# First attention of a four-layer block: another unit for the normalised input, the QKV products and the first two turns

## The diff under test

Only the table of the first attention (`WHEN[0]`) is changed. For groups 2 and 3, `stats` and `var` are one unit sooner, `xh` is one unit sooner, and the projections of the four sequences stand in units 3, 4, 4, 5 in place of 2, 3, 4, 5. For groups 1, 2 and 3 the turns and copies of the first two sequences are one unit later (the last copy of the second sequence stays in unit 12). `FIRST` overrides all of these for group 0, and `SECOND` overrides the statistics, the input and the projections for group 1. No instruction is added or removed, and the second attention's table is the same.

```diff
-        WHEN = ({"stats": -5, "var": -5, "xh": -3, "xt": -1, "project": (2, 3, 4, 5), "lo": (2, 3, 4, 5),
-                 "turn": (6, 10, 14, 17), "move1": (6, 10, 14, 17), "move2": (7, 11, 15, 18), "move3": (8, 12, 16, 18)},
+        WHEN = ({"stats": -6, "var": -6, "xh": -4, "xt": -1, "project": (3, 4, 4, 5), "lo": (3, 4, 4, 5),
+                 "turn": (7, 11, 14, 17), "move1": (7, 11, 14, 17), "move2": (8, 12, 15, 18), "move3": (9, 12, 16, 18)},
```

## What the kernel has to compute

```python
def _L0_xattn_ref(query, key, value, Wq, Wk, Wv, Wo):
    q = (query @ Wq.T).reshape(B, T, H, D).transpose(0, 2, 1, 3)
    k = (key @ Wk.T).reshape(B, T, H, D).transpose(0, 2, 1, 3)
    v = (value @ Wv.T).reshape(B, T, H, D).transpose(0, 2, 1, 3)
    scale = 1.0 / np.sqrt(D).astype(np.float32)
    att = jnp.einsum('bhqd,bhkd->bhqk', q, k) * scale
    att = jax.nn.softmax(att, axis=-1)
    y = jnp.einsum('bhqk,bhkd->bhqd', att, v)
    y = y.transpose(0, 2, 1, 3).reshape(B, T, C)
    return y @ Wo.T

x = x + _L0_xattn_ref(_layernorm(x, axis=-1), ctx_1024, ctx_1024, L0_xattn_Wq, L0_xattn_Wk, L0_xattn_Wv, L0_xattn_Wo)
```

## The kernel as it stood

| | |
|---|---|
| time, median of 3 runs | 555.64 us (554.12 to 560.83) |
| the profiled execution | 556.37 us, its span 554.3 us |
| TensorE busy | 437.8 us (79%) |
| VectorE busy | 406.6 us (73%) |
| ScalarE busy | 328.9 us (59%) |
| GpSimd busy | 140.5 us (25%) |
| mean granted clock of TensorE | 0.911 |

### Its profile

The page is one execution under the profiler, slowest core; times in us unless marked ns, Lnnn a source line. Parts: engine busy times, 40 slices in busy tenths (PEclk is TensorE's granted clock), DMA queues, the critical chain, the costliest instruction groups (busy, mean ns, idle before and its releaser), DMA issues.

```text
span 554.3 us, 9983 instructions
## 1 busy us (share of the span) xinstructions
PE 437.8 (79%) x3466; PEld 343.7 (62%) x3466; DVE 406.6 (73%) x1133; ACT 328.9 (59%) x745; POOL 140.5 (25%) x134
## 2 busy tenths in 40 slices
PE   3589898897679793766877868897868998999687
PEld 2456666674457582544655656565757787888677
DVE  3668777778748888758778778784798888983653
ACT  7578888899233143755966866964626527348130
POOL 3010101004221213223132132010553634526400
PEclk9699999998689896687997997999889999999798
DMA  6611121121000000010110100110000000000000
GB/s 201 207 29 49 30 58 41 39 43 35 21 2 1 0 21 19 20 38 21 40 39 19 40 21 20 39 40 2 0 2 0 1 2 20 1 19 2 1 20 19
DMA packets 24528, 16.88 MB, mean 30 GB/s; under 512 B 4128, under 2 KB 22176, under 8 KB 24352
## 3 DMA queue, kind: packets, MB, share of 16 engines
q1 hardware_dynamic: 24480, 16.26, 11.5%
HBM read 6.82 MB, written 1.05 MB: 14 GB/s over the span
## 4 chain that ended last, share of the span: by engine, by line
PE 40%; DVE 34%; ACT 16%; issue 8%; POOL 1%; DVEq 0%; ACTq 0%; POOLq 0%
PE bank L727 5%; PE bank L934 4%; PE bank L742 3%; DVE negm L1349 3%; PE bank L771 3%; PE bank L756 3%; ACT P L1046 3%; DVE XH L1230 2%; PE bank L754 2%; PE bank L780 2%; PE bank L878 2%; DVE TH L1648 2%; PE bank L713 2%; ACT KT L1034 2%; PE bank L880 2%
## 5 line engine op out<-in xcount | busy, mean ns | idle before, releaser
L1349 DVE TENSOR_REDUCE negm<-bank 128x4 bf16<-128x512 f32 x128 | 86.6, 687 | 16.6 <-PE bank L742 15.0
L1046 ACT ACTIVATE P<-bank 128x512 f32<-128x512 f32 x128 | 77.4, 605 | 22.5 <-PE bank L756 21.2
L742 PE MATMUL bank<-KD,QT 128*128 128x512 f32 x128 | 65.9, 527 | 16.6 <-DVE negm L1349 10.0
L727 PE MATMUL bank<-ident,QK 128*128 128x128 f32 x256 | 42.6, 321 | 37.0 <-DVE QK L1241 23.0
L756 PE MATMUL bank<-QD,KT 128*128 128x512 f32 x128 | 64.1, 501 | 0.0
L727 PEld LDWEIGHTS bank<-ident,QK 128*128 128x128 f32 x256 | 35.6, 167 | 45.0 <-DVE QK L1241 27.0
L754 PE MATMUL bank<-MT,sel 128*128 128x128 bf16 x512 | 52.9, 228 | 1.8 <-DVE MT L1358 1.8
L878 PE MATMUL bank<-wqkv_hi,QK 128*128 128x384 f32 x128 | 48.2, 377 | 3.5 <-DVE wide L1530 3.1
L584 POOL TENSOR_TENSOR rstd<-vpe,mhalf 128x4 f32<-128x4 f32 x16 | 16.2, 1013 | 133.7 <-DVE vpe L1224 133.7
L754 PEld LDWEIGHTS bank<-MT,sel 128*128 128x128 bf16 x512 | 31.1, 101 | 22.6 <-issue 16.2
L879 PE MATMUL bank<-wqkv_lo,QK 128*128 128x384 f32 x128 | 45.1, 352 | 0.0
(11 more groups left out here) (198 smaller groups left out, 1050.0 us busy)
## 6 DMA issues: line engine op xcount, KB each, us to landing
QD<-QT SPq DMA_DIRECT2D x128, 64.0 KB, 2.1
CT<-ctx_dram SPq DMA_DIRECT2D x8, 256.0 KB, 3.1
wide<-wqkv_dram SPq DMA_DIRECT2D x1, 1536.0 KB, 6.3
X<-x_dram SPq DMA_DIRECT2D x4, 256.0 KB, 5.3
out_dram<-X SPq DMA_DIRECT2D x4, 256.0 KB, 2.0
wmo<-wmo_dram SPq DMA_DIRECT2D x1, 512.0 KB, 6.9
wkv<-wkv_dram SPq DMA_DIRECT2D x2, 128.0 KB, 3.6
HT<-wg_dram SPq DMA_DIRECT2D x1, 192.0 KB, 5.5
```

Source lines behind the costliest of these rows:

```text
L727: i = nc.tensor.transpose(bank[SIDE[w]][:, t * S:(t + 1) * S], QK4[:, s, w, 4 * t:4 * t + 4].rearrange("p h a d -> p (h a d)"), ident[:])
L742: nc.tensor.matmul(bank[S_BANK[n % 2]][:], QT[:, s, t, :], KD[:, s % 2, t].rearrange("p j k -> p (j k)"), start=True, stop=True).then_inc( ...
L1046: nc.scalar.activation(P[:, n % PRING, :], bank[ST_BANK[n % 2]][:], ACT.Exp, scale=SCORE_SCALE)\
L1349: V_.tensor_reduce(negm[:, s, 4 * t:4 * t + 4], bank[S_BANK[n % 2]][:].rearrange("p (j k) -> p j k", j=4), AX, ALU.max, negate=True).then_ ...
```

## Forecast, written ahead of the run

The prediction took TensorE to set the pace in the first attention, so only its waits could be won: 2.5 + 1.5 - 0.8 = 3.2 us off 555.6, giving 552.4 us, with a range of 549.5 to 556.0 us.

## Measured

Change in run time: +1.2%.

The changed kernel takes 563.52 us (median of 4 runs, 563.15 to 563.89), against 555.83 us before (median of 4 runs, 554.12 to 560.83). The ratio is 1.0117 with a 95% interval of 1.0078 to 1.0156: slower by about 1.2%. One and the same kernel is granted another mean TensorE clock from run to run (the kernel before 0.902 to 0.925 in 45 runs) and its time goes with it, 552.2 to 561.3 us. The ratios leave out runs over 1.5% above the fastest of the same kernel; the medians do not.

A forecast was written before the change was run, and what follows sets the result against it.

The forecast's parts named there:

- TensorE sets the pace, only its waits can be won, and what is won or lost in this stage passes to the end: First attention: TensorE busy 30.87 of 35 us from 60 to 95 us; the feed-forward waits for this attention.
- The first turn one unit later wins back 2.5 of 3.1 us: First turn of every group: TensorE does scores and values products while low halves of Q and K finish; 2.5 us won.
- Statistics and input one unit sooner win 1.5 us: Where VectorE is behind: 1.5 of TensorE's 2.3 us waiting for maxima and before transposing the normalised input won.
- The 2.5 us of waiting for the KT copy stay: TensorE's 2.5 us wait for the KT copy is unchanged, as ScalarE's queue ahead of that copy is unchanged.
- Two projections in one unit cost 0.8 us: Third projection waits for the first's bank to be split: 0.3 to 0.4 us in each of two groups, 0.8 in all.
- The rival named for a longer time: Crowded splits and key copies delay ScalarE's exponentials, net loss about 1.5 us per group, plus lower clock: near 560 us; no separate chance.

## Looking back

### Why the prediction was wrong

The forecast was 552.4 us (549.5 to 556.0), 3.2 us faster; the kernel became 7.7 us slower in the first comparison (4 runs) and 3.6 us slower in a second one (6 runs). That it stays within 2% of the kernel before, to which the prediction gave 0.96, held; the direction and the reason did not. Of this, about 3 us are the schedule's, and the rest goes with a lower granted clock.

**The main cause is the place of the first two turns.** Moving the turns and key copies of the first two sequences one unit later, with nothing else, delayed the first three groups of the first attention by 2.9 us. The whole kernel took 562.05 us against 556.18 us in the medians, and 2.7 to 3.7 us more when runs of the same mean clock are compared. A turn transposes Q and K; ScalarE then makes four key copies of 0.58 us each. TensorE makes scores six units ahead, so the next group's first scores stand in unit 10 of a group's 16, and they need all four copies. From the start of the group's first turn to the last copy's end it took 4.59 us before (76.61 to 81.20 us) and 4.69 us after (77.96 to 82.65 us). What changed is how much work of TensorE lies between: without its wait it would have reached those scores 3.85 us after the turn's start (4.79 less the 0.94 waited), in place of 5.34 us. A wait of 1.0 us ahead of the turn became one of 0.94 us behind it. With the last two key copies moved ahead of one exponential of 0.60 us in ScalarE's queue, this wait fell to 0.33 us, and the first attention ended 1.3 us sooner than in the changed kernel. That shows both the resource (ScalarE's queue) and the lead that was missing.

The prediction went through these steps:

- *TensorE sets the pace, only its waits can be won, and what is won or lost in this stage passes to the end.* Right in the main. A pure delay of 4.0 us put into the first attention gave 558.4 us against 556.2 us in the medians, and about 3 us more at equal clock. But a wait won at one place can come back at the next, and that is what happened.
- *The first turn one unit later wins back 2.5 of 3.1 us.* This step failed: alone, the late turns lost 2.9 us where 2.5 us were to be won. The wait did go, 0.9 us in each of three groups, but the prediction stopped there and didn't ask who needs the turn's product next. Unit 10 took 0.98 us more in each group, and that alone cancels the gain. Two more losses follow in each group. With the second turn gone from unit 10, nothing covers ScalarE's copy of the sums: TensorE's weight load waits 0.37 us for it, and the delay grows by 0.3 us up to unit 12. And the second sequence's keys are late for unit 14: TensorE waits 0.94 us for them, and the delay grows by 0.4 us in two groups, where a wait of 0.5 us for maxima had stood before, and by 1.0 us in the third.
- *Statistics and input one unit sooner win 1.5 us.* The size was right and the reason was not complete. In the changed kernel the delay shrinks by 0.72 us between unit 14 and the next group's unit 0, in two groups, 1.4 us. Moved alone, the same step gained nothing: the wait for the query copy before the transpose went from 1.3 to nearly 0 us, and the wait for maxima rose from 1.0 to 2.3 us. The gain hangs on the rest of the change, which loses more than it brings.
- *The 2.5 us of waiting for the KT copy stay.* Right, 2.5 us in the trace after.
- *Two projections in one unit cost 0.8 us.* Mis-sized: 1.3 us, moved alone. The third projection waits 1.02 us in each group for the split of the first, and 0.65 us of that stay, since some 0.4 us are saved elsewhere. The prediction hadn't counted that ScalarE's copy of OT (the turned output) and its exponential now stand ahead of that split in its queue.
- *The rival named for a longer time* was ScalarE's crowded queue plus a lower clock, near 560 us. The direction was right, and a lower clock in the later stages did come. But it named late exponentials where late key copies were the cost, it had every group lose 1.5 us where the three groups lost 0.0, 0.7 and 2.0 us, and the range ended at 556.0 us, well short of it.

By these measurements the sum is 2.9 for the turns and 1.3 for the projections, less 1.4 for the input: 2.8 us later at the end of the third group, where the two traces show 2.73 us. The 1.4 us are read in the changed kernel itself and not in a run of their own.

**What the rest of the 7.7 us is.** The first attention gives 3.0 us of the 7.0 us between the two profiled spans. The rest comes later, in stages whose instructions are the same: 1.4 us up to the end of the second attention, 2.8 us from there to the first output of the fourth layer, and nothing behind it (0.2 us less). For the stretch of the 2.8 us, from its start to its end in each trace, the two traces have these rows, the kernel before first (length, PE, PEld, DVE, ACT, POOL busy, granted clock, DMA share, GB/s):

```profile
386.00:456.60 70.60, 58.47 (x326) 53.11 (x327) 58.99 (x155) 34.95 (x103) 34.52 (x18) 0.93 0.00 1
```

```profile
390.40:463.80 73.40, 61.53 (x326) 56.40 (x327) 58.53 (x155) 35.29 (x103) 34.48 (x18) 0.88 0.00 1
```

The same 326 matmuls keep TensorE busy for 61.53 us in place of 58.47 us. The granted clock, which is at either 1.2 or 2.4 GHz at any moment, is 0.88 of full speed on average in place of 0.93. When runs of the same mean clock are compared, over the whole kernel, the changed one is 2.0 to 3.0 us slower, which is about the first attention's loss. So the schedule explains about 3 us by its waits, and the rest goes with the lower clock of those four runs, 0.903 to 0.906. This clock differs between runs of one kernel: 45 runs of the kernel before spread from 0.902 to 0.925 and from 552.2 to 561.3 us.

The Trainium skill, "TensorE: Matmul & The Clock Gate", section "What's actually happening", says that the gate's activity window runs freely and isn't reset when a kernel starts, so that the moment at which the clock changes varies from run to run. The mean clock does vary from run to run here; that this is the reason for a spread of 9 us, no run here shows.

Open is why the changed kernel draws the low values more often, 9 of 10 runs at 0.908 or under against 12 of 45. So a part of the rest may belong to the schedule too. A delay of 4.0 us alone doesn't do it (2 of 10 runs, mean clock 0.916). The kernels with both turns late do it more (7 of 10 with the turns alone, 6 of 10 with the key copies brought forward), the projections alone less (3 of 10). No run here takes this apart further.

### What to carry to other kernels

When a step is moved behind a wait, follow its product to its next use and compare two spans from the trace: the time that the other engine needs for it, queue included, and the work that the pacing engine has in between. Here 4.6 us from the turn to the last copy met 5.3 us of work before, and 4.7 us met 3.9 us after. And put short copies that a pacing engine waits for ahead of long work with slack in an in-order queue, then test each part of a combined change alone, since one of them may pay only beside another. Where the clock differs from run to run, compare runs of the same mean clock.

### What the hardware showed

The four key copies fill 32 partitions each and take 0.58 us, as long as the KT copy of 128 partitions by 512 elements (0.59 us): ScalarE took the same time for a quarter of the partitions at the same 512 elements along the row, so keys spread in four blocks cost 2.3 us of its queue. The Trainium skill, "ScalarE: Activation LUTs", section "What ACT_TABLE_LOAD costs", puts an activation with immediate operands at 186 ns and 0.833 ns for each element of the row, an estimate of 0.61 us for 512; the exponentials here took 0.60 us, so the trace agrees.

The spread by granted clock, 9 us between the fastest and the slowest run of one kernel, was larger than the effect that was studied. At equal clock the changed kernel is 2.0 to 3.0 us slower; the medians of four runs each, those of the changed kernel all at 0.903 to 0.906, said 7.7 us.
